# Feed-forward tail: tile 1's input rounded ahead of the activations, tile 0's inner row scaled on ScalarE, fillers moved

## What was changed

ScalarE: in the last of the eight pairs of the state-space block the squares come ahead of the scaled copy. Tile 1's input is rounded directly after tile 0's is done, ahead of the first Silu, and copied out of PSUM after that Silu. Tile 0's inner row is scaled by ScalarE (`scaled`), behind the Silu of chunk 6; the rounding of its second part follows the Silu of chunk 7. VectorE computes only tile 0's row scale, and takes over the last part of tile 1: its integers and its copy out of PSUM. TensorE: the wait for all `us` chunks moves ahead of tile 0's transposes, with four fillers behind it, three more behind the transposes, and the ten fillers ahead of tile 1's transposes are gone; all three parts of tile 1 are transposed before its down matmuls.

```diff
--- before.py
+++ after.py
@@ -290,14 +290,14 @@
         ssm_act = Marks(sem("ssm_act"), dte=2, tap0=2, tap1=2, silu0=2, tap2=2, silu1=2, tap3=2, silu2=2, tap4=2, silu3=2, silu4=2)
         ssm_dve = Marks(sem("ssm_dve"), dta=1, a=1, cv0=2, cv1=2, cv2=2, gm=1, cv3=2, cv4=2, xdt=NT)
         late_pe = Marks(sem("late_pe"), ss=1, yo=NT, xqT0=1, gu0=2, xqT1=1, gu1=6, hqT0=2, hqT1=3)
-        late_act = Marks(sem("late_act"), xq0=1, xqT0=1, sg0=2, xq1=1, xqT1=1, sg1=6)
-        late_dve = Marks(sem("late_dve"), ms=1, xr=NT)
+        late_act = Marks(sem("late_act"), xq0=1, xqT0=1, xq1=1, sg0=1, xqT1=1, sg1=7)
+        late_dve = Marks(sem("late_dve"), ms=1, xr=NT, hsi=1, hq=1)
 
         def gate(n):
             return ("gu0", n + 1) if n < 2 else ("gu1", n - 1)
 
         def activated(n):
-            return ("sg0", n + 1) if n < 2 else ("sg1", n - 1)
+            return ("sg0", 1) if n == 0 else ("sg1", n)
 
         def wait(eng, s, value):
 
@@ -941,9 +941,12 @@
             for m in range(IT):
                 act.wait_ge(yz_ready, m + 1)
                 wait(act, o_done, m - 1)
-                act.activation(yn[:, m % 2], yz[:, m % 2], ACT.Copy, scale=ns[:, m:m + 1]).then_inc(yn_ready, 1)
+                if m + 1 < IT:
+                    act.activation(yn[:, m % 2], yz[:, m % 2], ACT.Copy, scale=ns[:, m:m + 1]).then_inc(yn_ready, 1)
                 wait(act, y2_added, m - 1)
                 act.activation(y2[:, m % 2], yz[:, m % 2], ACT.Square).then_inc(y2_ready, 1)
+                if m + 1 == IT:
+                    act.activation(yn[:, m % 2], yz[:, m % 2], ACT.Copy, scale=ns[:, m:m + 1]).then_inc(yn_ready, 1)
                 if m + 2 < IT:
                     exp_pair(m + 2)
                 if m == 0:
@@ -953,8 +956,15 @@
             def input_integers(t):
                 act.wait_ge(late_dve.sem, late_dve.at("xr", t + 1))
                 act.activation(xq[:, t], xr[:, t], ACT.Copy, bias=-ROUND).then_inc(late_act.sem, 1)
+
+            def input_turned(t):
                 act.wait_ge(late_pe.sem, late_pe.at(f"xqT{t}", 1))
                 act.activation(xqT[:, :, t * P:(t + 1) * P], PSb[:, 6 + t, 0:D].rearrange("p (k t) -> p k t", t=P), ACT.Copy).then_inc(late_act.sem, 1)
+
+            def scaled(part):
+                a_, b_, bank = PARTS[0][part]
+                act.wait_ge(late_dve.sem, late_dve.at("hsi", 1))
+                act.activation(hr[:, 0, a_ * P:b_ * P], hF[:, 0, a_ * P:b_ * P], ACT.Copy, bias=ROUND, scale=hsi[:, 0:1]).then_inc(hr_ready, 1)
 
             def integers(t, part):
                 a_, b_, bank = PARTS[t][part]
@@ -967,24 +977,25 @@
                 act.activation(hqT[:, a_:b_, t * P:(t + 1) * P], PSb[:, bank, 0:(b_ - a_) * P].rearrange("p (k t) -> p k t", t=P), ACT.Copy).then_inc(hqT_ready, 1)
 
             input_integers(0)
+            input_turned(0)
+            input_integers(1)
             for n in range(4 * NT):
                 act.wait_ge(gs_ready, n + 1)
                 if n >= 2:
                     act.wait_ge(hF_ready, n - 1)
                 act.activation(sgF[:, n % 2], gs[:, n % 2], ACT.Silu, scale=sx[:, n // 4:n // 4 + 1]).then_inc(late_act.sem, 1)
-                if n == 1:
-                    input_integers(1)
+                if n == 0:
+                    input_turned(1)
                 if n == 6:
+                    scaled(0)
+                    scaled(1)
                     integers(0, 0)
-                    integers(0, 1)
+            integers(0, 1)
             turned_part(0, 0)
             turned_part(0, 1)
             integers(1, 0)
             integers(1, 1)
             turned_part(1, 0)
-            integers(1, 2)
-            turned_part(1, 2)
-
         @block.vector
         def _(dve):
             step = Chain(dve, dve_step)
@@ -1339,8 +1350,14 @@
             def rounded(t):
                 dve.wait_ge(dve_step, step.base + step.n)
                 row_scales(hs[:, t:t + 1], hsi[:, t:t + 1], hmx[:, t])
+                if t == 0:
+                    dve.sem_inc(late_dve.sem, 1)
+                    return
                 for a_, b_, bank in PARTS[t]:
                     dve.tensor_scalar(hr[:, t, a_ * P:b_ * P], hF[:, t, a_ * P:b_ * P], hsi[:, t:t + 1], ROUND, ALU.mult, ALU.add).then_inc(hr_ready, 1)
+                a_, b_, bank = PARTS[1][2]
+                dve.wait_ge(hr_ready, len(PARTS[0]) + len(PARTS[1]))
+                dve.tensor_scalar(hq[:, 1, a_ * P:b_ * P], hr[:, 1, a_ * P:b_ * P], ROUND, None, ALU.subtract).then_inc(late_dve.sem, 1)
 
             def scale1(c):
 
@@ -1362,9 +1379,14 @@
             chunk_max(4 * NT - 2)
             chunk_max(4 * NT - 1)
             rounded(1)
-            a_, b_, bank = PARTS[1][1]
-            dve.wait_ge(late_pe.sem, late_pe.at("hqT1", 2))
-            dve.tensor_copy(hqT[:, a_:b_, P:T], PSb[:, bank, 0:(b_ - a_) * P].rearrange("p (k t) -> p k t", t=P)).then_inc(hqT_mid, 1)
+
+            def turned_part(part):
+                a_, b_, bank = PARTS[1][part]
+                dve.wait_ge(late_pe.sem, late_pe.at("hqT1", part + 1))
+                dve.tensor_copy(hqT[:, a_:b_, P:T], PSb[:, bank, 0:(b_ - a_) * P].rearrange("p (k t) -> p k t", t=P)).then_inc(hqT_mid, 1)
+
+            turned_part(1)
+            turned_part(2)
             for t in range(NT):
                 dve.wait_ge(inner_done, t + 1)
                 step(dve.tensor_tensor(of[:, t], PS[:, t, :], swb[:, GT * P:], ALU.mult))
@@ -1848,7 +1870,7 @@
 
             def turn_part(t, part):
                 a_, b_, bank = PARTS[t][part]
-                pe.wait_ge(hq_ready, t * len(PARTS[0]) + part + 1)
+                pe.wait_ge(hq_ready, min(t * len(PARTS[0]) + part + 1, 4))
                 for m in range(a_, b_):
                     mm = pe.transpose(PSb[:, bank, (m - a_) * P:(m - a_ + 1) * P], hq[:, t, m * P:(m + 1) * P], identb[:])
                 mm.then_inc(late_pe.sem, 1)
@@ -1860,22 +1882,24 @@
                 if b_ == FT:
                     mm.then_inc(inner_done, 1)
 
+            pe.wait_ge(us_ready, 4 * NT)
+            stay_awake(4, 2)
             turn_part(0, 0)
             turn_part(0, 1)
+            stay_awake(3, 2)
             pe.wait_ge(hqT_ready, 1)
             down_part(0, 0)
             pe.wait_ge(hqT_ready, 2)
             down_part(0, 1)
-            pe.wait_ge(us_ready, 4 * NT)
-            stay_awake(10, 2)
             turn_part(1, 0)
             turn_part(1, 1)
+            pe.wait_ge(late_dve.sem, late_dve.at("hq", 1))
+            turn_part(1, 2)
             pe.wait_ge(hqT_ready, 3)
             down_part(1, 0)
-            turn_part(1, 2)
             pe.wait_ge(hqT_mid, 1)
             down_part(1, 1)
-            pe.wait_ge(hqT_ready, 4)
+            pe.wait_ge(hqT_mid, 2)
             down_part(1, 2)
```

## The program it belongs to

```python
# end of the state-space block
y = y * silu(z)
var = jnp.mean(jnp.square(y), axis=-1, keepdims=True)
y = y * jax.lax.rsqrt(var + EPS) * norm_scale
return y @ W_out

# feed-forward block, width 512, inner width 1408, QMAX = 127
def _quant_dequant(v, axis):
    scale = jnp.max(jnp.abs(v), axis=axis, keepdims=True) / QMAX
    scale = jnp.maximum(scale, EPS)
    q = jnp.clip(jnp.round(v / scale), -QMAX, QMAX)
    return q * scale
xq = _quant_dequant(x, -1); w1q = _quant_dequant(w_gate_up, -1)
gate, up = split(einsum('bsh,oh->bso', xq, w1q))
h = jax.nn.silu(gate) * up
hq = _quant_dequant(h, -1); w2q = _quant_dequant(w_down, -1)
x = x + einsum('bsi,oi->bso', hq, w2q)
```

## Where the time went without the edit

| what | value |
|---|---|
| time, median of 3 runs | 1048.62 us (1045.37 to 1048.76) |
| the profiled execution | 1046.65 us, span 1044.7 us |
| TensorE matmuls busy | 990.0 us, 95% of the span |
| VectorE busy | 734.7 us, 70% |
| ScalarE busy | 575.3 us, 55% |
| GpSimd busy | 290.8 us, 28% |
| feed-forward block, first gate chunk scaled to last down matmul | 1014.2 to 1040.7 us of the span |

### One profiled run, no edit

How to read it: one execution, slowest core, us unless ns; L and a number is a source line. 1 busy time by engine, 2 the same in 40 slices (tenths; PEclk the granted TensorE clock), 3 DMA queues, 4 the chain that set the end, 5 groups by cost and what they waited for, 6 DMA issues and landing times.

```text
span 1044.7 us, 17977 instructions
## 1 busy us (share of the span) xinstructions
PE 990.0 (95%) x6612; PEld 789.3 (76%) x6612; DVE 734.7 (70%) x1449; ACT 575.3 (55%) x1257; POOL 290.8 (28%) x210
## 2 busy tenths in 40 slices
PE   7999999999999799999999999999999999989996
PEld 5545689999997667588777878878888787868643
DVE  2566546555553679888887987978877787648555
ACT  3435344444442320287767767776676777836633
POOL 6910054444442300000002222422405423013422
PEclk9999999999999899999999999999999999999998
DMA  8560067665531332121013443424313203074100
GB/s 273 128 244 1 3 197 263 220 220 216 211 121 51 98 101 88 43 82 59 21 24 77 81 129 49 102 41 92 84 37 96 72 1 97 1 274 193 66 1 20
DMA packets 65981, 109.16 MB, mean 104 GB/s; under 512 B 19409, under 2 KB 44145, under 8 KB 64754
## 3 DMA queue, kind: packets, MB, share of 16 engines
q1 hardware_dynamic: 65906, 108.17, 34.0%
HBM read 103.24 MB, written 4.91 MB: 104 GB/s over the span
## 4 chain that ended last, share of the span: by engine, by line
PE 77%; DVE 13%; ACT 5%; issue 2%; DMA 1%; POOL 1%; SPq 0%; DVEq 0%; POOLq 0%; ACTq 0%
PE PS L1658 16%; PE PS L1531 12%; PE PS L1647 10%; PE PS L1635 8%; PE PS L1550 6%; PE PS L1620 4%; PE PS L1750 3%; DVE scores L1164 2%; PE PS L1672 2%; ACT scores L840 1%; PE PS L1431 1%; PE PS L1793 1%; PE PS L1590 1%; PE PS L1379 1%; PE PS L1599 1%
## 5 line engine op out<-in xcount | busy, mean ns | idle before, releaser
L1217 DVE TENSOR_TENSOR pL<-PS,pH 128x512 fp32r<-128x512 f32 x256 | 175.8, 687 | 63.3 <-ACT pH L864 62.9
L864 ACT ACTIVATE pH<-PS 128x512 fp32r<-128x512 f32 x256 | 151.8, 596 | 100.2 <-PE PS L1647 100.2
L840 ACT ACTIVATE scores<-scores,nmX 128x512 f32<-128x512 f32 x256 | 185.2, 724 | 18.5 <-DVE nmX L1168 18.5
L1164 DVE TENSOR_SCALAR_CACHE_REDUCE scores<-PS 128x512 f32<-128x512 f32 x256 | 172.5, 682 | 14.6 <-PE PS L1635 14.3
L1658 PE MATMUL PS<-pH,kvH 128*128 128x256 f32 x512 | 164.6, 321 | 6.6 <-ACT xnT L849 6.6
L1647 PE MATMUL PS<-ident,scores 128*128 128x128 f32 x1024 | 157.1, 276 | 1.1 <-DVE pL L1217 0.9
L1658 PE MATMUL PS<-pL,kvH 128*128 128x256 f32 x512 | 144.0, 281 | 0.0
L1658 PE MATMUL PS<-pH,kvL 128*128 128x256 f32 x512 | 143.7, 281 | 0.0
L1647 PEld LDWEIGHTS PS<-ident,scores 128*128 128x128 f32 x1024 | 117.5, 140 | 31.7 <-issue 16.4
L1658 PEld LDWEIGHTS PS<-pH,kvH 128*128 128x128 f32 x512 | 96.9, 189 | 10.8 <-issue 10.6
L1658 PEld LDWEIGHTS PS<-pL,kvH 128*128 128x128 f32 x512 | 97.3, 190 | 0.0
(11 more groups left out here) (307 smaller groups left out, 2256.0 us busy)
## 6 DMA issues: line engine op xcount, KB each, us to landing
rawG<-in_wg SPq DMA_DIRECT2D x16, 768.0 KB, 5.6
rawU<-in_wu SPq DMA_DIRECT2D x16, 768.0 KB, 7.2
rawD<-in_wd SPq DMA_DIRECT2D x16, 768.0 KB, 6.2
wrow<-in_w SPq DMA_DIRECT2D x11, 512.0 KB, 4.4
xn<-in_w1t SPq DMA_DIRECT2D x11, 512.0 KB
wturned<-turned SPq DMA_DIRECT2D x4, 1056.0 KB, 13.4
wb<-w_rows SPq DMA_DIRECT2D x32, 128.0 KB, 3.3
wqX<-in_wqX SPq DMA_DIRECT2D x16, 256.0 KB, 2.5
```

The lines of the kernel that those rows point to most:

```text
L840: act.activation(at, at, ACT.Exp, bias=nmX[:, p % 2, h, q:q + 1], accum_out=csum[:, p % 2, NT * h + q, c:c + 1]).then_inc(exp_done, 1)
L864: act.activation(pH[:, i % 4], PS[:, 2 + i % 2, :].rearrange("p (k t) -> p k t", t=T), ACT.Copy).then_inc(pH_ready, 1)
L1164: dve.tensor_scalar(sp_[:, h, q, c * CH:(c + 1) * CH], PS[:, 4 * q + h, :], 1.0, None, ALU.mult, ALU.max, accum_out=cmax[:, h, q, c:c + 1] ...
L1217: dve.tensor_tensor(pL[:, i % 4], PS[:, 2 + i % 2, :].rearrange("p (k t) -> p k t", t=T), pH[:, i % 4].bitcast(F32), ALU.subtract).then_in ...
```

## Measured

Run time stayed within half a per cent, down by 0.48%.

The change made the kernel faster: 1041.77 us median against 1047.57 us for the kernel before on the same chips, a ratio of 0.9952 with a 95% interval of 0.9932 to 0.9973. That is about 5.0 us off (1047.57 x 0.0048), between 2.8 and 7.1; the two medians themselves lie 5.8 us apart. The forecast was 5.1 us off and 1043.5 us.

A forecast was written before the change was run, and what follows sets the result against it. The prediction took a chain hopping between VectorE, ScalarE and TensorE, with no engine full, to bound the last 30 us. It summed 0.1 + 0.6 + 4.4 = 5.1 us off 1048.62 to 1043.5 us, range 1040.5 to 1046.8.

The forecast's parts named there:

- the large step: TensorE around tile 0's down matmuls: less idle, ten fillers gone; about 4.4 us if the clock holds, roughly 2 if not.
- two cases: TensorE's clock from tile 0's turn on: holding, given 6 in 10, about 4.4 us there; falling again, roughly 2 us.
- The forecast's own step from 1040.7 to 1036 us: End of the last matmul: near 1036 instead of 1040.7 us with the clock held, counted as about 4.4 us.
- The ten fillers ahead of tile 1's transposes delay work that is ready: TensorE behind tile 0's down matmuls: ten fillers took 2.57 us although tile 1's integers were ready near 1032.5.
- The new fillers cut TensorE's idle time: TensorE ahead of tile 0's down matmuls: four fillers split 2.75 us of idle into about 2.0 and 0.4 us.
- the likeliest case: Clock holds, 6 in 10: tile 0's down matmuls end near 1032, tile 1's turn starts at once; total 5.1 us off.
- ScalarE takes the two scalings of tile 0's inner row from VectorE: Between the last two Silus: ScalarE has about 1 us more, as much as VectorE saves; net 0.
- ScalarE rounds tile 1's input ahead of the first Silu: Block start: TensorE's wait goes, the table load delays the first Silu about 1.5 us; third gate chunk gains 0.6 us.
- In the last pair the squares ahead of the scaled copy: Last pair: squares go first, but TensorE is still busy with the previous projection; frees an estimated 0.1 us.
- The stated way to end slower: Last Silu 2.5 us later, clock low through tile 1's down matmuls, another 2.4 us: about 1051 us; slower given 0.03.

## Afterwards

### Why the prediction was right in its sum, and where a step missed

The main cause of the gain is that the transposes of tile 1's inner row no longer stand behind ten fillers (matmuls whose results nobody reads) and a long stretch of half-clock matmuls. Between the start of tile 0's down matmuls and the start of tile 1's transposes the kernel before took 7.27 us and the changed one 2.96, 4.3 us less, in a tail (first gate chunk to last addition) that shrank by 3.5 us. Taking out the ten fillers alone, in the kernel before, cut the same stretch to 3.96 us and the whole kernel to 1044.49 us from 1046.45, ratio 0.9974 (0.9949 to 0.9999), and all that followed took 4.56 us as before. Of the 4.3 us the fillers are 2.6; the rest comes from tile 0's down matmuls, which were back at full clock sooner (4.87 us before, 2.92 after), and for that part the cause is only probable, as said below. Against the 4.3 us stands that tile 0's down matmuls start later behind the first gate chunk, by 0.95 us. The forecast named the fillers and the clock, called them the large step, and came out at 5.1 us in sum; measured were 5.0 (2.8 to 7.1).

The agreement of the sums is in part luck. The forecast had two cases, 5.1 us off if the clock holds and about 2.7 off (0.1 + 0.6 + 2) if it falls again. In the traced execution it fell, and yet the gain was well above 2.7 us: 3.9 by the two traces, from the last projection but one to the last addition, and 5.0 (2.8 to 7.1) by all executions. The forecast's own step from 1040.7 to 1036 us is also 4.7 us with the 0.6 of the input order in it, so 4.1 beyond that and not 4.4. Point by point:

- **The ten fillers ahead of tile 1's transposes delay work that is ready, 2.57 us.** Right. Tile 1's integers had been ready for about 4 us when its transposes started, and with the fillers gone all that followed took 4.56 us as before.
- **The new fillers cut TensorE's idle time, so that the clock holds (6 in 10) and this step gives 4.4 us; otherwise about 2.** Here the likeliest case failed, and so did the size of the other one. The idle ahead of the four fillers was 2.25 us (2.0 had been estimated), and the clock fell all the same, to 0.50 from 1024 to 1027 in the trace. What the forecast had not seen is the middle: the clock stayed low for 3.4 us instead of 6.8, and tile 0's eleven down matmuls took 2.92 us instead of 4.87. The seven new fillers probably shorten the low stretch: with them it lasted 3.4 us in all three traces in which the clock fell here, without them 6.8, 6.8 and 3.4. With the seven alone taken out the tail was 25.07 us instead of 23.68. With twelve more fillers directly behind the gate matmuls the clock held and the tail was 22.43 us: the fallen clock still costs 1.25 us. In that run the result of the last down matmul is taken up 21.70 us behind the first gate chunk, where the forecast, with the clock held, had the last matmul end near 21.8 (1036 less 1014.22).
- **ScalarE takes the two scalings of tile 0's inner row from VectorE: net 0.** Off by a little, and the reasoning was too coarse. VectorE starts the seventh gate chunk (chunk 6) earlier (with the input order it is 1.26 us), but tile 0's transposes then start 3.69 us behind it instead of 2.15, since ScalarE needs 1.64 us for what VectorE did in 1.08 and the rounding queues up behind. Undoing the move alone lengthened the tail by 0.44 us; undoing it with the clock held lengthened it from 22.43 to 22.86 us, so the move is worth 0.4 us. The move pays not because tile 0 gains but because, with the scaling on VectorE, tile 0's integers are ready sooner and stand waiting: TensorE's list has the wait for VectorE's last up chunk (`us`), which comes 0.9 us later along with chunk 6, and four fillers ahead of tile 0's transposes.
- **ScalarE rounds tile 1's input ahead of the first Silu: 0.6 us, in spite of the Silu's table load.** Mechanism right, size short where the clock falls. The load did move into the open: it began at 1010.31, as the second rounding ended, and took 1.28 us. By the Trainium skill, "ScalarE: Activation LUTs", section "Table sets: the hidden batching unit", copy is one of the cheap functions that every set holds; a load that stays in front of the first Silu, behind both roundings, agrees with that. Its section "What ACT_TABLE_LOAD costs" measured about 1283 ns for the load, and the trace agrees with 1.28 us. With a full clock the third gate chunk came 0.48 us sooner (3.86 instead of 4.34 us behind the first), and by the kernel's waits it was the product of the first chunk that ended last ahead of it, at 1013.27, as forecast. Missed was the clock: with the old order TensorE stood still for 1.95 us there, and in two of three traced executions the clock then fell; with the new order it fell there in none of five. With the old order put back alone, chunk 6 came 1.84 us later and the kernel took 1044.62 us, ratio 0.9974 (0.9951 to 0.9996).
- **In the last pair the squares ahead of the scaled copy: 0.1 us.** Small, but 0.37: from the last projection but one to VectorE's reading of the row sums it was 3.18 us before and 2.81 after. No run put this order back alone.

So the sum came out while its largest term counted on a clock that didn't hold, which cost 1.25 us, and others were too low by 0.3 (squares), 0.4 (scaling) and, in some executions, over 1 us (input order). The stated way to end slower, a late last Silu together with a clock low through tile 1's down matmuls, didn't come about: those took 2.56 us on the chain, at full clock.

Of the 8.2 us between the two profiled spans 4.3 lie in code that wasn't changed: there the execution before had five half-clock stretches of 3.4 us and the one after two, and the starts of matching instructions move apart by 1.6, 1.5 and 0.9 us across three of them. Two things stay open. Why the clock falls at these places in one execution and not in another isn't known. And how often it falls in the wait for tile 1's input is known from three traces with the old order and five with the new, so the average worth of that edit is not; nor does one trace of each kernel show that the new fillers are what makes the low stretch short.

### What to carry to other kernels

Fillers that keep TensorE's clock up belong where the engine would idle, not in front of work that is ready: the same kernel lost 2.6 us to ten fillers ahead of ready transposes and won 1.25 us of the tail by twelve that start as the idle begins. When a wait of one engine seems to cost only its own length, look at the granted clock behind it as well: closing a 1.9 us wait at the start of this block was worth 0.5 us at full clock and 1.8 us where the clock fell behind it. Before moving an operation to an engine with time to spare, go through the order of the waits on the engine that consumes the result, for that decides whether an earlier operand is used at all.

### What the runs showed of the hardware

- The clock fell after TensorE had idled 1.95 us ahead of tile 1's input transposes (old input order) in two of three executions, and stayed up in the third after 1.94 us, though its instructions up to there are those of one of the two. Around tile 0's transposes it fell in all six kernels in which TensorE idled 2.25 to 3.61 us in one piece there, and in neither of the two in which no pause was over 0.55 us. With the same 2.75 us of idle it fell later once and was low for 3.4 us instead of 6.8, so that tile 0's down matmuls took 4.13 us instead of 4.87.
- Ahead of the last projection but one, in code that is the same, one execution had five stretches of 3.4 us at 0.50 and another two; the second was 4.3 us ahead by then.
- A fallen clock about doubles the time of a matmul: weight loads of successive down matmuls stand 0.43 us apart at 0.50, and the matmuls stand 217 ns apart at 1.00 (1.52 us for seven). The Trainium skill, "TensorE: Matmul & The Clock Gate", section "Wait — 56ns, not 53.3ns?", has 426.7 and 215.7 ns for matmuls of 512 columns; the traces agree to about 1%.
- ScalarE's scaling of 1,408 float32 elements per row took 1.64 us with a scale per row, VectorE's 1.08 us; ScalarE's rounding of the same to bfloat16, with no operand for the scale, 1.45 us.
